# Five early weight chunks split into f16 halves on GpSimd instead of ScalarE and VectorE

## The edit

The chunks 1 to 5 are split by GpSimd, in twelve instructions of 512 columns for each chunk: four that scale the chunk in place in `stage`, four that copy to f16, four that subtract. Chunks 1 to 4 stand ahead of the powers of group 0 to 3 in GpSimd's program, chunk 5 behind the last powers. ScalarE and VectorE keep chunks 6 and 7 in the attention phase and all later ones, and wait for GpSimd's counts ahead of them.

```diff
-FILL = [[1], [2], [3], [4, 5], [6, 7]]
+SPLIT_FILL = [[1], [2], [3], [4], [5]]
+FILL = [[], [], [], [], [6, 7]]
...
+PIECE = 512
...
@@ gpsimd
+            def split(n):
+
+                pool.wait_ge(w_in[n % NSTAGE], 16 * (n // NSTAGE + 1))
+                whole = stage[:, n % NSTAGE].rearrange("p (c n) -> p c n", n=PIECE)
+                upper, lower = (w[:, n * CHUNK:(n + 1) * CHUNK].rearrange("p (c n) -> p c n", n=PIECE) for w in (w_hi, w_lo))
+                for c in range(CHUNK // PIECE):
+                    ins = pool.tensor_scalar(whole[:, c], whole[:, c], W_SCALE, None, ALU.mult)
+                ins.then_inc(w_scaled, 1)
+                pool.wait_ge(w_scaled, n)
+                for c in range(CHUNK // PIECE):
+                    ins = pool.tensor_copy(upper[:, c], whole[:, c])
+                ins.then_inc(w_hi_made, 1)
+                pool.wait_ge(w_hi_made, n)
+                if n == 1:
+                    pool.wait_ge(w_lo_made, 1)
+                for c in range(CHUNK // PIECE):
+                    ins = pool.tensor_tensor(lower[:, c], whole[:, c], upper[:, c], ALU.subtract)
+                ins.then_inc(w_lo_made, 1)
+
             for t in range(NG):
+                for n in SPLIT_FILL[t]:
+                    split(n)
                 if t + 2 < NG:
                     power_x(t + 2)
                 power_x2(t)
+            for n in SPLIT_FILL[NG]:
+                split(n)
...
@@ scalar, upper(n)
+                act.wait_ge(w_hi_made, n - 1)
...
-                    else:
-                        upper(FILL[t + 1][0])
                     turned_u(t - 1)
-                for n in FILL[t + 1][t >= 2:]:
+                for n in FILL[t + 1]:
                     upper(n)
...
@@ vector, lower(n)
                 if n > 0:
                     dve.wait_ge(w_hi_made, n)
+                    dve.wait_ge(w_lo_made, n)
```

More of the change, by code:

```diff
@@ L186, in gated_attention_moe @@
         const_made, const_chain = sem("const_made"), sem("const_chain")
-        w_hi_made, w_lo_made = sem("w_hi_made"), sem("w_lo_made")
+        w_hi_made, w_lo_made, w_scaled = sem("w_hi_made"), sem("w_lo_made"), sem("w_scaled")
         setup_pe, setup_copied, vectors_made = sem("setup_pe"), sem("setup_copied"), sem("vectors_made")
```

## The program it belongs to

```python
def _L0_ffn_ref(x, gamma, beta, router_w, W1, W2):      # E = 8 experts, K = 2, D = 256, H = 1024
    ...
    xn = (x - mu) * jax.lax.rsqrt(var + EPS) * gamma + beta
    logits = jnp.einsum('btd,ed->bte', xn, router_w)
    probs = jax.nn.softmax(logits / TEMP, axis=-1)
    w, idx = jax.lax.top_k(probs, K)
    ...
    h = jax.nn.silu(jnp.einsum('btd,edf->betf', xn, W1))
    y = jnp.einsum('betf,efd->betd', h, W2)
    out = jnp.einsum('bte,betd->btd', wdense, y)
    return out + res
x = x + jnp.tanh(g_xattn[0]) * _L0_xattn_ref(_layernorm(x, axis=-1), ctx_1024, ctx_1024, Wq, bq, Wk, bk, Wv, bv)
x = x + jnp.tanh(g_ffn[0]) * _L0_ffn_ref(_layernorm(x, axis=-1), gamma, beta, router_w, W1, W2)
```

## Where the time went without the edit

| what | before |
|---|---|
| median of 3 runs | 345.81 us (345.22 to 347.02) |
| the profiled execution | 346.19 us |
| its span in the profile | 344.4 us |
| TensorE (PE) busy | 285.0 us, 83% |
| VectorE (DVE) busy | 209.9 us, 61% |
| ScalarE (ACT) busy | 147.3 us, 43% |
| GpSimd (POOL) busy | 170.8 us, 50% |
| `w_lo` on VectorE (L597) | 36.4 us in 16 instructions |
| `w_hi` on ScalarE (L440) | 28.4 us in 15 instructions |

### Profiler output for the unedited kernel

How to read it: one execution, slowest core, us unless ns; L and a number is a source line. 1 busy time by engine, 2 the same in 40 slices (tenths; PEclk the granted TensorE clock), 3 DMA queues, 4 the chain that set the end, 5 groups by cost and what they waited for, 6 DMA issues and landing times.

```text
span 344.4 us, 8894 instructions
## 1 busy us (share of the span) xinstructions
PE 285.0 (83%) x3152; PEld 250.5 (73%) x3153; DVE 209.9 (61%) x547; ACT 147.3 (43%) x246; POOL 170.8 (50%) x158
## 2 busy tenths in 40 slices
PE   7788998912865786969998999899989998999640
PEld 2666787611364686959998999899989998999530
DVE  2878999989658197664645465546555555555300
ACT  1356978771464174614342534243434343434200
POOL 4323506203326345585666566666666666666520
PEclk9899988965788699989999999999999999999965
DMA  7963554684418989657877687777777777776226
GB/s 231 385 228 123 181 187 145 221 307 198 143 28 274 371 284 367 190 170 193 268 204 256 186 271 221 236 201 256 228 229 212 245 226 232 209 247 173 32 29 244
DMA packets 32579, 74.30 MB, mean 216 GB/s; under 512 B 4647, under 2 KB 18637, under 8 KB 32173
## 3 DMA queue, kind: packets, MB, share of 16 engines
q1 hardware_dynamic: 22544, 59.51, 46.7%
q0 software_dynamic: 8544, 9.99, 17.0%
q10 hardware_dynamic: 1469, 4.51, 3.3%
HBM read 27.06 MB, written 11.29 MB: 111 GB/s over the span
## 4 chain that ended last, share of the span: by engine, by line
PE 58%; DMA 14%; DVE 12%; issue 5%; POOL 4%; ACT 2%; SPq 1%; POOLq 0%; DVEq 0%; ACTq 0%
PE ps L999 9%; PE ps L1001 8%; PE ps L1000 8%; PE ps L1016 7%; PE ps L1017 7%; PE ps L1018 7%; DMA z_rows<-arena,dst 7%; DMA arena<-u_rows,src 6%; PE ps L981 2%; DVE arena L747 2%; POOL slot_w L392 2%; PE ps L894 2%; DMA xs<-in_x 2%; DVE w_lo L597 2%; DVE stats L604 2%
## 5 line engine op out<-in xcount | busy, mean ns | idle before, releaser
L999 PE MATMUL ps<-arena,xs 128*128 128x128 f16 x576 | 103.0, 224 | 6.4 <-issue 6.2
L1000 PE MATMUL ps<-arena,xs 128*128 128x128 f16 x576 | 103.0, 224 | 0.0
L1001 PE MATMUL ps<-arena,xs 128*128 128x128 f16 x576 | 103.0, 224 | 0.0
L558 ACT ACTIVATE ps<-ps 128x512 f32<-128x512 f32 x74 | 43.0, 581 | 132.6 <-PE ps L1001 132.6
L808 DVE SCALAR_TENSOR_TENSOR arena<-ps,arena 128x512 f16<-128x512 f32 x74 | 47.7, 686 | 80.6 <-ACT arena L564 78.2
L407 POOL DMA_INDIRECT z_rows<-arena,dst x37 | 59.9, 1618 | 71.0 <-DVE arena L801 62.4
L1016 PE MATMUL ps<-w_hi,arena 128*128 x296 | 81.7, 276 | 3.1 <-issue 3.1
L1017 PE MATMUL ps<-w_lo,arena 128*128 x296 | 81.5, 275 | 0.0
L1018 PE MATMUL ps<-w_hi,arena 128*128 x296 | 81.4, 275 | 0.0
L999 PEld LDWEIGHTS ps<-arena,xs 128*128 128x128 f16 x576 | 57.9, 101 | 9.3 <-issue 9.0
L1000 PEld LDWEIGHTS ps<-arena,xs 128*128 128x128 f16 x576 | 58.0, 101 | 0.2
(11 more groups left out here) (172 smaller groups left out, 327.9 us busy)
## 6 DMA issues: line engine op xcount, KB each, us to landing
xs<-w_hi SPq DMA_DIRECT2D x36, 512.0 KB, 3.3
xs<-w_lo SPq DMA_DIRECT2D x36, 512.0 KB, 4.4
stage<-in_L_ffn_W SPq DMA_DIRECT2D x16, 1024.0 KB, 6.5
xs<-in_x SPq DMA_DIRECT2D x4, 512.0 KB, 7.1
u_rows<-arena ACTq DMA_DIRECT2D x4, 512.0 KB, 5.4
z_rows<-xs ACTq DMA_DIRECT2D x1, 2048.0 KB, 6.3
out<-z_rows SPq DMA_DIRECT2D x2, 1024.0 KB, 6.5
arena<-u_rows,src POOLq DMA_INDIRECT x39, 4.0
```

The lines of the kernel that those rows point to most:

```text
L558: act.activation(ps[:, 2 + half], ps[:, half], ACT.Silu, scale=1.0 / (W_SCALE * X_SCALE)).then_inc(silu_done, 1)
L999: pe.matmul(o, hi[:, part], xh[:, s, k], start=(k == 0), stop=False)
L1000: pe.matmul(o, hi[:, part], xl[:, s, k], start=False, stop=False)
L1001: ins = pe.matmul(o, lo[:, part], xh[:, s, k], start=False, stop=(k == KD - 1))
```

## Timing with the edit

Change in run time: +9.1%.

The changed kernel takes 378.09 us (median of 4 runs, 376.33 to 381.5) where the kernel before, run beside it, takes 346.41 us (345.22 to 347.24). The ratio is 1.0914, 95% interval 1.0851 to 1.0978: 31.7 us slower. The profiled execution took 381.5 us, 3.4 us over its median, so its span (379.7 us against 344.4) overstates the loss a little.

The account below looks back on a forecast made before the run. The attention phase's serial relay, held up by in-order GpSimd's chunks of 9.2 us, was taken to bound the kernel: last logits at about 86.5 us against 70.18, so 345.8 + 16.3, about 362 us, range 354 to 371.

Parts of the forecast that it names:

- nearly nothing of what leaves ScalarE and VectorE stood on the path: Attention phase: of the lower halves only those of chunks 6 and 7, 4.40 us, stand on the chain, and they stay.
- the powers behind the chunks come late: GpSimd in the attention phase: the power for x of group 3 ready at 44.1 us against 37.70, 6.4 us late.
- the chunks 6 and 7 wait for chunk 5: End of the attention phase: chunk 5 ends at 81.1 us, VectorE's lower halves of 6 and 7 at 85.5.
- the tiles and the end shift by the same amount: After the last logits: gathers, tiles and the end all shift with the logits' delay of 16.3 us.
- a one-input piece of 512 columns: GpSimd's scale and copy: about 0.54 us each, sized from a memset of 420 columns that took 0.44.
- The two-input piece: GpSimd's subtraction: 1.2 us each, from two of 624 columns in 2.91 us; a chunk estimated at 9.2 us.
- From the end of chunk 5 to the last logits: VectorE's lower halves of 6 and 7 take 4.4 us more, to 85.5; the last normalisation brings logits to about 86.5.
- The strongest rival named ahead: GpSimd's pieces several times quicker, later waits hide the rest, VectorE saves a few us: 343 us; faster by over 0.5%: 0.03.

## Afterwards

### Why the prediction was right in direction and too small in size

**The main cause.** The change hands GpSimd, which takes its instructions in order, about 63.5 us of work (five chunks of 12.7 us) inside a phase in which the other engines wait for GpSimd's small power steps and, at the end, for its fifth chunk. From 34.7 us to the end of chunk 5 at 94.9 us GpSimd was busy 58.15 of 60.20 us, so the phase now lasts as long as its work does: the last routing logits were read at 102.23 us instead of 70.18, and these 32.05 us account for the measured loss of 31.7 (378.09 us against 346.41). Leaving out the scaling alone, 5.9 us of each chunk, brought the logits 17.85 us forward and the kernel to about 362.6 us. Moving GpSimd's power for the normalisation of group 3 ahead of the chunk that held it back, with the work unchanged, let that step begin 9.2 us earlier and left the kernel at 378.64 us.

**What the prediction had right.** It said that nearly nothing of what leaves ScalarE and VectorE stood on the path, that the powers behind the chunks come late, that the chunks 6 and 7 wait for chunk 5, and that the tiles and the end shift by the same amount. All four hold. VectorE's and ScalarE's busy times fell and nothing was gained by it; the stretch from the last logits to the first gather stayed at 19 us.

**The step that failed.** The prediction took a one-input piece of 512 columns on GpSimd as 0.54 us, from a memset, which reads nothing and computes nothing, and used that for both the copy and the scale. The copy took 0.57 to 0.61 us. The scale took 1.47: 5.9 us for a chunk where 2.2 had been set down. The two-input piece, sized at 1.2 us from a two-input row of 624 columns, took 1.12. A chunk is thus 12.7 to 12.8 us and not 9.2. The four chunks behind the powers of group 0 took 51.1 us where 36.8 had been forecast, 14.3 more. With a start 1.0 us later, 0.2 us more for the powers and 1.7 us less idle time, chunk 5 ended at 94.9 us where 81.1 was forecast. The measured time, 378.09 us, lies 16 us over the 362 forecast and above the range, which ended at 371.

That the kind of instruction is what costs was shown by putting other instructions in the place of the scale: products and sums with a scalar took 1.47 to 1.49 us for 512 columns in place or not and to f16 or f32, a plain f32 copy 0.58.

**A smaller miss.** From the end of chunk 5 to the last logits it took 7.3 us, not 5.4, and by another path. The prediction let the logits wait for VectorE's lower halves of the chunks 6 and 7, with the last normalisation right behind. VectorE had these done at 100.06 us and then waited 2.18 us more for TensorE. The chain ran from chunk 5's copy through ScalarE, which found both buffers ready at once, split them one behind the other (90.42 to 94.2 us) and only then normalised:

```profile
90.42 3.91 ACT L466 ACTIVATE w_hi<-stage 128x2048 f16<-128x2048 f32 x2 [16.55 <-POOL w_hi L378]
```

```profile
95.37 4.69 DVE L622 SCALAR_TENSOR_TENSOR w_lo<-stage,w_hi 128x2048 f16<-128x2048 f32 x2 [12.33 <-POOL w_lo L384]
102.23 0.19 DVE L684 COPY lg<-ps 128x32 f32<-128x32 f32 x1 [2.18 <-PE ps L940]
```

TensorE, which had done nothing for 18 us, then began at half its clock. Its timeline in the changed kernel and then in the kernel before, the same transposes and fillers (matmuls that only keep TensorE busy) of the last group:

```profile
96.35 1.97 PE L929 MATMUL ps<-ident,arena 128*128 128x128 f32 x8 [18.07 <-ACT arena L523]
98.11 1.91 PE L860 MATMUL ps<-ones_b 128*128 128x512 bf16 x4
```

```profile
65.58 1.10 PE L904 MATMUL ps<-ident,arena 128*128 128x128 f32 x8 [0.26 <-ACT arena L497]
66.51 1.03 PE L835 MATMUL ps<-ones_b 128*128 128x512 bf16 x4
```

**The strongest rival named ahead** was that GpSimd's pieces would be several times quicker than the trace of the kernel before suggested and the rest would hide behind later waits. A chunk took longer than forecast, and no later wait took anything up.

The Trainium skill, "GPSIMD Engine Reference", section 4.1 (Engine selection), says that one-input work on GpSimd is "roughly line-rate". The copies of this case agree (0.57 to 0.61 us for 512 columns); the operation with a scalar does not, at 1.47 us, and the measurement decides. The Trainium skill, "GPSIMD Engine Reference", section 3.1 (Elementwise — side-by-side cycle accounting), gives 4497 ns for a two-input f32 addition over 2048 columns; the four subtractions of a chunk took 4.49 us together and agree.

### What to carry to other kernels

An engine that looks half idle over the whole span may be the one that the others wait for in the stage where the work is put; add up what it would have to do between two of its hand-overs there, and compare with the gap that it has there. Size a new instruction from a row of the same kind of instruction on the same engine, never from a memset. Once one in-order engine is full, moving an urgent step ahead of a long one need not help: here it brought that step 9.2 us forward, the last logits 1.6 us and the kernel nothing (378.64 us), while less work on the engine brought about 15.5 us.

### What the runs showed of the hardware that was not expected

- On GpSimd an operation of a tensor with a scalar is slower than a two-input product (of a tensor with itself): 1.47 us against 1.02 for 512 f32 columns, and 0.58 for a copy.
- GpSimd and VectorE hold each other up, both ways. In the kernel before, GpSimd's power of four columns took 1.01 us alone and 3.01 with VectorE's two-input split of 2048 columns beside it; it ended at 37.39 us, 0.9 us behind the split. The first two rows are GpSimd, the third VectorE:

```profile
32.72 1.01 POOL L346 TENSOR_TENSOR rstd<-var,expo 128x4 f32<-128x4 f32 x1
34.38 3.01 POOL L336 TENSOR_TENSOR rstd<-var,expo 128x4 f32<-128x4 f32 x1 [0.65 <-DVE var L614]
```

```profile
34.21 2.28 DVE L597 SCALAR_TENSOR_TENSOR w_lo<-stage,w_hi 128x2048 f16<-128x2048 f32 x1
```

  The Trainium skill, "GPSIMD Engine Reference", section 1 (Specifications), has the two engines share the way into SBUF, contended when VectorE's instruction reads two SBUF inputs; the split reads two, and the 3.01 us agree.

  The other way, one of VectorE's operations on four columns took up to 1.13 us in the changed kernel, where it took 0.16 before. The row below ended at 31.25 us, with the piece that GpSimd had under way (31.22):

```profile
30.13 1.12 DVE L679 TENSOR_SCALAR var<-mv 128x4 f32<-128x4 f32 x1
```

  This is why VectorE was hardly relieved. Up to the last logits it gave up five splits, 11.3 us of work (18.2 to 6.9), and its busy time fell by 2.95 us (56.57 to 53.62): its short operations grew beside GpSimd's pieces, those on `var` alone from 1.9 to 5.2 us.
- TensorE's granted clock was 0.50, its level of 1.2 GHz, from 84 to 95 us, in which it had no matmul at all, and the transposes and fillers that followed took 1.97 and 1.91 us instead of 1.10 and 1.03. From the first of these transposes to the end of the last logits' matmuls it took 5.8 us instead of 4.4. A delay on another engine thus cost a little more than itself here.
